# Sampling attention: keys and values prepared two sequences ahead, two of five one-hot pieces on ScalarE, and the weighing of values on VectorE

## The chip, the cores and the metric

The kernel runs on one core of one Trainium2 chip. The number compared is the device time of one execution in microseconds (us). The engines are named in the profile as PE (TensorE), ACT (ScalarE), DVE (VectorE), POOL (GpSimd) and SP (SyncE, which here only issues transfers). The kernel is a chain of seven stages (three attentions, a Fourier layer and three expert layers), one after the other on the same 32 sequences of 128 tokens by 128 features. The change touches the third stage alone, the sampling attention.

## The reference

Each token and head looks at five fractional positions of another sequence. The keys and values at the two cells around each position are gathered and mixed, the scores of the five samples go through a softmax, and the values are summed with those weights:

```python
K = jnp.einsum('bmd,ed->bme', k, Wk) + bk
V = jnp.einsum('bmd,ed->bme', v, Wv) + bv
...
x0 = jnp.floor(ix)
dx = ix - x0
...
sk = 0.5 * (w0 * _gather_pad0(Kh, i0) + w1 * _gather_pad0(Kh, i1))
sv = 0.5 * (w0 * _gather_pad0(Vh, i0) + w1 * _gather_pad0(Vh, i1))
scores = jnp.einsum('bhqd,bhqkd->bhqk', Qh / math.sqrt(HD), sk)
attn = jax.nn.softmax(scores, axis=-1)
ctx = jnp.einsum('bhqk,bhqkd->bhqd', attn, sv)
```

with 16 heads of 8 features and 5 samples per head, 80 positions per token.

## The kernel before

The stage works on one sequence b per step, 32 steps in all. Four sequences make a group, and steps come in four kinds by b mod 4. Every engine has its own program with its own order, written by hand; semaphores tie them. A wait blocks everything behind it on the same engine.

**The gather** is a product with one-hots. SP writes the 80x128 places of a sequence to HBM and reads them back broadcast to all 128 partitions (`spread_places`, five pieces of 128x2048 bf16, one for each sample). VectorE turns a piece into a one-hot by comparing it with the partition's number (`onehot`, L1055). TensorE multiplies each head's one-hot with its keys and values (`sample`, L863, 48 small matmuls a piece). Keys and values are needed to more than bf16 precision, so they are split in three bf16 parts: ScalarE copies the high part out of PSUM (`high_part`, L940), VectorE takes the rest (`rest_part`, L1050), GpSimd makes the middle and the low part (`split_kv`, L740 and L742), and SP shifts all three by one row with two transfers (`shift_kv`), for the second cell. All this is done for sequence b+1 during step b. The one-hots of b+1 are made during step b too.

**The rest of a step.** VectorE multiplies sampled keys with queries (`key_products`, L1064, one for each piece); after the fifth it makes the scores (L1070 and four short operations behind it). ScalarE takes the exponentials (L952). VectorE normalises them (`weights`, L1081, L1082, L1084). GpSimd multiplies them with the cell weights (`sample_weights`, L747) and the result with the sampled values (`weigh_values`, L756, 128x1280 f32). TensorE sums those over the ten parts (`sum_ctx`, L873, 20 matmuls), ScalarE copies the sum (`copy_ctx`, L957), and TensorE projects it (`project_out`).

**Order of a step b on ScalarE**: last `copy_values` of b-1, `copy_ctx` of b-2, `exps` of b-1, `high_part` of b+1, then `copy_values` (L946) of pieces 0 to 3 of b with `copy_qn` and `copy_rows` of b+2 between them, and, where b mod 4 is 0, `copy_q` of the next group (L922).

**Order on TensorE**: piece 0 of b, then `project_kv` of b+1 (L840, L841) and `sum_ctx` of b-2, then piece 1, `project_out` of b-2, pieces 2 to 4 with `turn_q`, `turn_rows` and, where b mod 4 is 0, `project_q` and `offsets` (L825, L826) of the next group between them; `offsets` comes before the last half of piece 4 and waits for `copy_q`. Piece n may only start when the values of piece n-4 are copied, since there are four PSUM banks for it.

**Order on VectorE**: fifth key product and scores of b-1, first key product of b, `rest_part`, a one-hot, `weights` of b-1, `update` of b-2, then key products and one-hots in turn. Where b mod 4 is 0, `cell_weights` and `wrap_turns` (eight operations, 128x320) follow, the second waiting for `offsets`; where it is 1, eleven such operations stand between the one-hots; where it is 2, one (`place_rows`).

The step of the sequence b will be measured below from the exponentials of b-1 to those of b, which are at the same place in each step. The functions:

## Time and profile before

| | us |
|---|---|
| median of 3 runs | 2919.96 (2915.26 to 2923.53) |
| the profiled execution, its own time | 2911.52 |
| its span | 2909.7 |
| busy in the span: PE, DVE, POOL, ACT | 1996.3, 1587.1, 1172.3, 926.5 |
| sampling stage, first to last sampling matmul | 405.2 to 862.3 |

The stage takes about a sixth of the span. Within it the four kinds of step repeat with 58 us for four. Idle time of an engine in a row stands behind it in square brackets, with what ended it. PEclk is the clock granted to TensorE, 1.00 being 2.4 GHz and 0.50 being 1.2 GHz.

### The profile page before, as it was taken

Reading aid. Unit: us, or ns where it says so; the run is one execution under the profiler, and the core shown is the slowest. Engines: PE = TensorE matmul, PEld = TensorE weight load, DVE = VectorE, ACT = ScalarE, POOL = GpSimd, SP = SyncE. Lnnn points to the kernel's source line nnn. Section 1 sums busy time; section 2 is a strip of 40 time slices with the busy share of each in tenths; the row PEclk is TensorE's granted clock in tenths of the full one; section 3 lists DMA queues with packets and bytes.
Section 4 is the critical chain, followed back from the end, with each engine's and each line's share of the span. In section 5 each row is a group of like instructions: output and inputs, shape, how many; then the busy total and the mean of one; then the engine's idle time right before and its main releaser. Section 6 shows DMA issues by size and latency. Waiting matters only on the chain.

```text
span 2909.7 us, 67644 instructions
## 1 busy us (share of the span) xinstructions
PE 1996.3 (69%) x21992; PEld 1611.6 (55%) x21993; DVE 1587.1 (55%) x4478; ACT 926.5 (32%) x2717; POOL 1172.3 (40%) x1231
## 2 busy tenths in 40 slices
PE   3999857887882795599999964955333275877760
PEld 2666647787772464377777753643222144766650
DVE  3666569999975334655555554445565651222225
ACT  2333212221222242356666621312222113444430
POOL 1000123333335444222222223221677763777771
PEclk9999868888885898599999975985555578898985
DMA  2000035665543122000000031112111333333326
GB/s 84 1 0 1 6 124 194 199 210 194 190 158 127 48 72 85 16 1 0 0 0 0 0 134 49 34 43 83 44 49 49 89 95 87 104 96 97 98 54 260
DMA packets 149020, 231.02 MB, mean 79 GB/s; under 512 B 32815, under 2 KB 109163, under 8 KB 147243
## 3 DMA queue, kind: packets, MB, share of 16 engines
q1 hardware_dynamic: 123747, 181.87, 19.8%
q0 software_dynamic: 25088, 46.59, 4.8%
q8 instruction: 128, 2.10, 0.3%
q14 instruction: 57, 0.47, 0.1%
HBM read 172.82 MB, written 60.02 MB: 80 GB/s over the span
## 4 chain that ended last, share of the span: by engine, by line
PE 39%; issue 19%; DVE 14%; POOL 14%; ACT 6%; DMA 4%; SPq 2%; DVEq 1%; POOLq 0%; ACTq 0%
POOL m_sorted_x L1985 8%; POOL m_y L2008 4%; ACT scratch L1435 3%; PE psum L2138 3%; PE psum L1324 2%; PE psum L2132 2%; PE psum L432 2%; PE psum L2158 2%; PE psum L1333 2%; PE psum L1349 2%; PE psum L453 2%; PE psum L1377 2%; PE psum L863 2%; DVE scratch L2477 2%; DVE scratch L1055 1%
## 5 line engine op out<-in xcount | busy, mean ns | idle before, releaser
L1985 POOL DMA_INDIRECT m_sorted_x<-scratch x352 | 342.7, 973 | 128.5 <-issue 103.7
L2454 DVE COPY scratch<-psum 88x512 f32<-88x512 f32 (+2 forms) x156 | 107.3, 688 | 419.6 <-PE psum L2145 414.1
L2008 POOL DMA_INDIRECT m_y<-xnT,scratch x224 | 220.2, 983 | 220.2 <-ACT xnT L2250 142.7
L863 PE MATMUL psum<-scratch 128*128 128x32 bf16 x7680 | 218.6, 179 | 69.7 <-issue 34.2
L1220 POOL TENSOR_TENSOR scratch<-scratch 128x1024 f32<-128x1024 f32 x64 | 121.4, 1897 | 351.9 <-DVE scratch L1268 351.9
L863 PEld LDWEIGHTS psum<-scratch 128*128 128x128 bf16 x7680 | 214.1, 97 | 79.9 <-issue 70.0
L2138 PE MATMUL psum<-scratch,xnT 128*128 x784 | 187.6, 384 | 89.1 <-issue 60.9
L2008 POOL DMA_INDIRECT m_y<-scratch x200 | 196.6, 983 | 95.8 <-issue 47.9
L1435 ACT ACTIVATE scratch<-psum,scratch 128x128 f32<-128x128 f32 x512 | 179.7, 376 | 136.1 <-DVE scratch L1261 136.1
L2138 PEld LDWEIGHTS psum<-scratch,xnT 128*128 128x128 f32 x784 | 134.8, 209 | 116.6 <-issue 106.6
L2158 PE MATMUL psum<-scratch 88*128 (+2 forms) x1248 | 174.2, 284 | 26.7 <-DVE scratch L2454 9.3
L2158 PEld LDWEIGHTS psum<-scratch 88*128 88x128 f32 (+2 forms) x1248 | 157.0, 197 | 37.3 <-issue 36.9
L1055 DVE TENSOR_SCALAR scratch<-scratch 128x2048 bf16<-128x2048 bf16 x160 | 165.6, 1047 | 13.8 <-DMA scratch<-a_places 13.4
L242 PE MATMUL psum<-consts,ln_xn 128*128 128x128 f32 x192 | 62.7, 463 | 151.1 <-DVE ln_xn L217 140.8
L1261 DVE TENSOR_REDUCE scratch<-psum 128x4 f32<-128x512 f32 x128 | 82.5, 686 | 150.5 <-PE psum L1324 150.5
L740 POOL TENSOR_TENSOR scratch<-scratch 128x256 bf16<-128x256 f32 x32 | 32.9, 1027 | 295.7 <-DVE scratch L1050 295.7
L946 ACT ACTIVATE scratch<-psum 128x256 f32<-128x256 f32 x160 | 61.5, 384 | 277.7 <-DVE scratch L1064 277.5
L2243 ACT ACTIVATE xnT<-psum 128x352 f32<-128x352 f32 (+2 forms) x156 | 79.1, 507 | 180.2 <-PE psum L2138 100.9
L242 PEld LDWEIGHTS psum<-consts,ln_xn 128*128 128x128 f32 x192 | 34.7, 184 | 178.1 <-DVE ln_xn L217 167.7
L1254 DVE TENSOR_SCALAR scratch<-psum,scratch 128x128 f32<-128x128 f32 x256 | 87.5, 404 | 46.8 <-PE psum L1349 46.8
L1435 ACT ACTIVATION_READ_ACCUMULATOR scratch<-psum,scratch 128x1 f32 x512 | 110.3, 215 | 0.0
L2050 PE MATMUL psum<-scratch,consts_bf 128*128 128x64 bf16 (+1 forms) x16 | 5.0, 314 | 150.6 <-DVE scratch L2374 150.6
(334 smaller groups left out, 4901.3 us busy)
## 6 DMA issues: line engine op xcount, KB each, us to landing
scratch<-a_places SPq DMA_DIRECT2D x160, 512.0 KB, 6.4
scratch<-m_sorted_x SPq DMA_DIRECT2D x432, 65.0 KB, 1.8
scratch<-m_y SPq DMA_DIRECT2D x16, 1024.0 KB, 5.6
scratch<-in_m_up SPq DMA_DIRECT2D x1, 5808.0 KB
m_sorted_x<-scratch POOLq DMA_INDIRECT x352
m_sorted_x<-in_m_pad SPq DMA_DIRECT2D x83, 65.0 KB, 2.5
scratch<-scratch SPq DMA_DIRECT2D x32, 168.0 KB, 2.6
scratch<-in_ctx SPq DMA_DIRECT2D x2, 2048.0 KB, 12.0
```

The lines of the kernel that those rows point to most:

```text
L242: ins = nc.tensor.transpose(core.bank[half][:, b % 2 * P:(b % 2 + 1) * P], xn[:, b * P:(b + 1) * P], core.ident)
L863: ins = nc.tensor.matmul(sampled[c % 4][:, h * 4 * DH:(h + 1) * 4 * DH], hots[b % 2][:, at:at + P], k5[:, s, :, :, h * DH:(h + 1) * DH], s ...
L1055: nc.vector.tensor_scalar(piece, piece, token, None, ALU.is_equal).then_inc(hot.sem, 1)
L1220: nc.gpsimd.tensor_tensor(rows3, rows3, share[:, at:at + 8].unsqueeze(2).to_broadcast([P, 8, P]), ALU.mult).then_inc(norm.sem, 1)
L1254: ins = nc.vector.tensor_scalar(qT[:, at:at + P], proj_bank[0][:, i * P:(i + 1) * P], gain[:, ds(col, 1)], shift[:, ds(col, 1)], ALU.mult, ...
L1261: ins = nc.vector.tensor_reduce(nm[:, heads(b, half, part)], nat_bank[part].rearrange("p (t k) -> p t k", t=4), X, ALU.max, negate=True)
L1435: ins = nc.scalar.activation(probs_of(b, half, part)[:, i * P:(i + 1) * P], nat_bank[part][:, i * P:(i + 1) * P], ACT.Exp, bias=nm[:, cols ...
L1985: nc.gpsimd.indirect_dma_start(out=sorted_x, out_offset=bass.IndirectOffsetOnAxis(ap=index[i][:, n:n + 1], axis=0), in_=staged[i][:, n * R ...
L2008: nc.gpsimd.indirect_dma_start(out=y_rows, out_offset=bass.IndirectOffsetOnAxis(ap=y_index[q][:, i:i + 1], axis=0), in_=ys[q % RING][:, i ...
L2138: ins = nc.tensor.matmul(out, lhs, up[:, ds(e * (2 * width), 2 * width)], start=True, stop=True)
L2158: ins = nc.tensor.matmul(bank[1][:, (s * PER + i) * P:(s * PER + i + 1) * P], hTs[u % 2][0:rows, j * P:(j + 1) * P], down[0:rows, ds(e * ( ...
L2454: nc.vector.tensor_copy(hTs[u % 2][0:rows], bank[6 + u % 2][0:rows, :]).then_inc(hc.sem, 1)
```

## The change

There are four buffers of keys and values instead of two, so they are projected, split and shifted for b+2 during step b. The middle part is made by ScalarE (`middle_part`) instead of GpSimd. Pieces 0 and 1 of the one-hots are made by ScalarE with two activations on each half of a piece: the square of (partition's number minus place), then relu of (1 minus square). VectorE weighs the values. The parts behind it are `squares`, `hits`, and a semaphore `hota` on which TensorE waits for pieces 0 and 1.

```diff
-    kvs = [arena.take(3 * GT, BF16) for _ in range(2)]
+    kvs = [arena.take(3 * GT, BF16) for _ in range(GB)]
...
         def split_kv(g, b):
-            p.wait_ge(kvd.sem, kvd.at(g, b + 1))
             k4 = parts(b)
-            nc.gpsimd.tensor_tensor(k4[:, 1, 0], kvr, ones[:, 0:1].to_broadcast([P, 2 * P]), ALU.mult).then_inc(kvl.sem, 1)
             p.wait_ge(kvl.sem, kvl.at(g, 2 * b + 1))
             nc.gpsimd.tensor_tensor(k4[:, 2, 0], kvr, k4[:, 1, 0], ALU.subtract).then_inc(kvl.sem, 1)
...
         def step(g, b):
+            if more(g, b + 3):
+                turn_in(g, b + 3)
             if more(g, b + 2):
-                turn_in(g, b + 2)
-            if more(g, b + 1):
-                split_kv(g, b + 1)
+                split_kv(g, b + 2)
             if b and more(g, b - 1):
                 sample_weights(g, b - 1)
-                weigh_values(g, b - 1)
...
+        def middle_part(g, b):
+            a.wait_ge(kvd.sem, kvd.at(g, b + 1))
+            nc.scalar.activation(parts(b)[:, 1, 0], kvr, ACT.Copy).then_inc(kvl.sem, 1)
+
+        def halves(b, k, half):
+            at = k * PIECE + half * (PIECE // 2)
+            return hots[b % 2][:, at:at + PIECE // 2]
+
+        def squares(g, b, k, half):
+            if half == 0:
+                a.wait_ge(landed[b % 2][k].sem, landed[b % 2][k].at(g, 16 * (b // 2 + 1)))
+            nc.scalar.activation(halves(b, k, half), halves(b, k, half), ACT.Square, bias=token, scale=-1.0) \
+                .then_inc(sq.sem, 1)
+
+        def hits(g, b, k, half):
+            a.wait_ge(sq.sem, sq.at(g, 2 * (b * BY_ACT + k) + half + 1))
+            ins = nc.scalar.activation(halves(b, k, half), halves(b, k, half), ACT.Relu, bias=ones[:, 0:1], scale=-1.0)
+            if half == 1:
+                ins.then_inc(hota.sem, 1)
...
+            if more(g, b + 2):
+                high_part(g, b + 2)
+            copy_values(g, b, 0)
             if more(g, b + 1):
-                high_part(g, b + 1)
-            copy_values(g, b, 0)
+                squares(g, b + 1, 0, 0)
+                squares(g, b + 1, 0, 1)
             copy_values(g, b, 1)
+            if more(g, b + 2):
+                middle_part(g, b + 2)
+            if more(g, b + 1):
+                hits(g, b + 1, 0, 0)
+                hits(g, b + 1, 0, 1)
...
             copy_values(g, b, 2)
+            if more(g, b + 1):
+                squares(g, b + 1, 1, 0)
+                squares(g, b + 1, 1, 1)
             if b % GB == 0 and more(g, b + 4):
                 copy_q(g, b + 4)
             copy_values(g, b, 3)
-
+            if more(g, b + 1):
+                hits(g, b + 1, 1, 0)
+                hits(g, b + 1, 1, 1)
...
             key_products(g, b, 0)
-            if more(g, b + 1):
-                rest_part(g, b + 1)
-                onehot(g, b + 1, 0)
+            if more(g, b + 2):
+                rest_part(g, b + 2)
             if b:
                 weights(g, b - 1, c)
...
+            if b:
+                key_products(g, b, 1)
+                weigh_values(g, b - 1)
             for k in range(1, NK):
-                if k < NK - 1:
+                if k < NK - 1 and not (b and k == 1):
                     key_products(g, b, k)
-                if more(g, b + 1):
+                if k >= BY_ACT and more(g, b + 1):
                     onehot(g, b + 1, k)
```

On ScalarE, the loop's step with b mod 4 equal to 1. Before, from the exponentials on (`att_nms` is the semaphore of the scores, `att_nat` that of the key products, `att_aon` that of the weighed values):

```order
L952 ACTIVATE scratch<-scratch 128x80 [waits att_nms]
L937 REGISTER_ALU
L939 REGISTER_ALU [waits att_pj]
L940 ACTIVATE scratch<-psum 128x256 [waits att_av]
L944 REGISTER_ALU
L946 ACTIVATE scratch<-psum 128x256 [waits att_aon,att_nat]
L944 REGISTER_ALU
L946 ACTIVATE scratch<-psum 128x256 [waits att_aon,att_nat]
L931 REGISTER_ALU
L932 REGISTER_ALU [waits a1_rtt]
L933 ACTIVATE scratch<-psum 80x128 [waits a1_stored]
```

And now, from the first copy of values on (L965 is `copy_values`, L952 the squares, L943 `middle_part`, L957 the hits, L932 `copy_rows`):

```order
L965 ACTIVATE scratch<-psum 128x256 [waits att_aon,att_nat]
L951 REGISTER_ALU
L952 ACTIVATE scratch<-scratch 128x1024 [waits a1_landed00]
L952 ACTIVATE scratch<-scratch 128x1024
L963 REGISTER_ALU
L965 ACTIVATE scratch<-psum 128x256 [waits att_aon,att_nat]
L943 ACTIVATE scratch<-scratch 128x256 [waits att_kvc]
L956 REGISTER_ALU
L957 ACTIVATE scratch<-scratch 128x1024 [waits a1_sq]
L956 REGISTER_ALU
L957 ACTIVATE scratch<-scratch 128x1024 [waits a1_sq]
```

Two long activations and a copy now stand ahead of the middle part, and two more ahead of `copy_rows`.

On GpSimd, a step of the loop before (`att_kvc` is the rest made by VectorE, `att_qm_p` the normalised exponentials, `att_nmc` the sample weights):

```order
L735 ISA [waits att_pj]
L735 COPY scratch<-ctxT 128x128
L738 REGISTER_ALU
L740 TENSOR_TENSOR scratch<-scratch 128x256 [waits att_kvc]
L741 REGISTER_ALU
L742 TENSOR_TENSOR scratch<-scratch 128x256 [waits a1_kvl]
L745 REGISTER_ALU
L747 TENSOR_TENSOR scratch<-scratch 128x160 [waits att_qm_p]
L754 REGISTER_ALU [waits att_nmc]
L756 TENSOR_TENSOR scratch<-scratch 128x1280 [waits att_aoc,att_mx]
```

And now (L743 subtracts for the low part, L748 is `sample_weights`):

```order
L736 REGISTER_ALU
L738 ISA [waits att_pj]
L738 COPY scratch<-ctxT 128x128
L742 REGISTER_ALU
L743 TENSOR_TENSOR scratch<-scratch 128x256 [waits a1_kvl]
L746 REGISTER_ALU
L748 TENSOR_TENSOR scratch<-scratch 128x160 [waits att_qm_p]
```

The subtraction for the low part still stands ahead of the sample weights, but `a1_kvl` is now raised by ScalarE's middle part.

On VectorE, a stretch of a step now, behind `rest_part`; L1123 to L1126 normalise, L1140 is the update of x, L1106 a key product, L1133 `weigh_values`:

```order
L1123 TENSOR_REDUCE scratch<-scratch 128x16 [waits att_nmt]
L64 REGISTER_ALU
L1124 RECIPROCAL scratch<-scratch 128x16 [waits att_chain]
L64 REGISTER_ALU
L1126 SCALAR_TENSOR_TENSOR scratch<-scratch 128x80 [waits att_nmc,att_chain]
L1140 ISA [waits att_yd]
L1140 TENSOR_TENSOR x<-x,psum 128x128
L1101 REGISTER_ALU
L1106 TENSOR_TENSOR scratch<-psum,scratch 128x256 [waits att_av]
L1132 REGISTER_ALU [waits att_mx,att_nmc]
L1133 TENSOR_TENSOR scratch<-scratch 128x1280 [waits att_aoc]
```

`weigh_values` waits there for `att_nmc`, the sample weights, and everything behind it on VectorE (two key products and three one-hots, then the scores) waits with it.

## Rows read from the trace of the kernel before

**Rows 1.** windows, one per step: length, busy PE PEld DVE ACT POOL, PEclk, DMA, GB/s

```profile
573.20:586.40 13.20, 10.10 (x237) 9.54 (x236) 11.37 (x22) 2.72 (x10) 5.47 (x5) 0.87 0.68 221
586.40:602.00 15.60, 15.38 (x373) 14.56 (x369) 14.20 (x28) 3.60 (x12) 5.49 (x5) 1.00 0.74 258
602.00:619.50 17.50, 10.60 (x211) 9.92 (x207) 16.36 (x32) 2.81 (x10) 5.28 (x5) 0.71 0.51 174
619.50:631.50 12.00, 11.27 (x301) 10.94 (x298) 11.34 (x22) 3.16 (x10) 5.71 (x5) 1.00 0.44 139
```

**Rows 2.** timeline (start us, us) of the step of 619.5 to 631.5

```profile
619.48 0.27 ACT L952 ACTIVATE scratch<-scratch 128x80 f32<-128x80 f32 x1 [0.20 <-DVE scratch L1076]
...
620.16 0.43 DVE L1050 TENSOR_TENSOR scratch<-psum,scratch 128x256 f32<-128x256 f32 x1 [0.33 <-ACT scratch L940]
...
621.86 0.67 DVE L1084 SCALAR_TENSOR_TENSOR scratch<-scratch 128x80 f32<-128x80 f32 x1
...
624.21 2.52 DVE L1055 TENSOR_SCALAR scratch<-scratch 128x2048 bf16<-128x2048 bf16 x1
...
626.97 1.40 DVE L1055 TENSOR_SCALAR scratch<-scratch 128x2048 bf16<-128x2048 bf16 x2
...
628.74 1.49 DVE L1070 TENSOR_REDUCE scratch<-scratch 128x160 f32<-128x1280 f32 x1
...
631.50 0.27 ACT L952 ACTIVATE scratch<-scratch 128x80 f32<-128x80 f32 x1 [1.12 <-DVE scratch L1076]
```

**Rows 3.** groups of instructions inside the stage: busy, mean ns

```profile
L1055 DVE TENSOR_SCALAR scratch<-scratch 128x2048 bf16<-128x2048 bf16 x160 | 165.6, 1047 | 13.8 <-DMA scratch<-a_places 13.4
...
L756 POOL TENSOR_TENSOR scratch<-scratch 128x1280 f32<-128x1280 f32 x31 | 80.2, 2588 | 5.9 <-POOL scratch L747 5.3
...
L742 POOL TENSOR_TENSOR scratch<-scratch 128x256 bf16<-128x256 f32 x31 | 21.6, 696 | 2.4
...
L747 POOL TENSOR_TENSOR scratch<-scratch 128x160 f32<-128x160 f32 x31 | 16.9, 545 | 10.4 <-DVE scratch L1084 10.4
...
L735 POOL COPY scratch<-ctxT 128x128 f32 x24 | 16.8, 702 | 0.0
```

**Rows 4.** groups of instructions over the whole run, other lines with similar work

```profile
L516 ACT ACTIVATE scratch<-psum 128x512 f32<-128x512 f32 x128 | 69.6, 596 | 76.6 <-PE psum L437 76.6
...
L2204 ACT ACTIVATE scratch<-scratch 128x1024 f32<-128x1024 f32 x8 | 8.4, 1057 | 40.3 <-DMA m_sorted_x<-scratch 40.3
...
L922 ACT ACTIVATE scratch<-psum,scratch 128x512 f32<-128x512 f32 x8 | 5.5, 688 | 5.1 <-PE psum L819 5.1
...
L2477 DVE TENSOR_TENSOR scratch<-scratch 128x1024 f32<-128x1024 f32 x16 | 19.5, 1220 | 37.5 <-DMA scratch<-m_y 37.5
```

**Rows 5.** timeline, ScalarE, two activations of 1024 elements back to back

```profile
888.89 1.99 ACT L2204 ACTIVATE scratch<-scratch 128x1024 f32<-128x1024 f32 x2
```

**Rows 6.** timeline, the step after 644.10, TensorE at full clock

```profile
650.14 0.43 PE L825 MATMUL psum<-scratch 128*128 128x80 f32 x2
...
654.73 2.39 PE L873 MATMUL psum<-consts,scratch 128*128 128x128 f32 x20
...
657.26 0.27 ACT L957 ACTIVATE scratch<-psum 128x128 f32<-128x128 f32 x1
```

**Rows 7.** timeline, the same products at the lower TensorE clock

```profile
672.05 1.20 PE L840 MATMUL psum<-scratch 128*128 128x256 f32 x2
...
673.90 3.45 PE L873 MATMUL psum<-consts,scratch 128*128 128x128 f32 x20
```

**Rows 8.** timeline, the start of the stage

```profile
365.06 2.73 POOL L729 MEMSET scratch<- 128x1536 bf16 x2
...
368.13 2.03 POOL L230 TENSOR_TENSOR ln_rstd<-ln_moments,consts 128x4 f32<-128x4 f32 x2 [0.34 <-DVE ln_moments L210]
```

**Rows 9.** timeline, the exponentials of the last steps

```profile
842.83 0.27 ACT L952 ACTIVATE scratch<-scratch 128x80 f32<-128x80 f32 x1 [0.76 <-DVE scratch L1076]
...
857.13 0.26 ACT L952 ACTIVATE scratch<-scratch 128x80 f32<-128x80 f32 x1
```

More of the change, by code:

```diff
@@ L651, in stage_attention1 @@
     PIECE = H * P
+    BY_ACT = 2
     SCALE = 0.5 / DH ** 0.5
@@ L695, in stage_attention1 @@
     kvl = core.counter("a1_kvl", 2 * GB)
-    kvx = core.counter("a1_kvx", 32 * GB)
+    kvx = [core.counter(f"a1_kvx{i}", 16 * GB) for i in range(2)]
     kzero = core.sem("a1_kzero")
@@ L801, in sp @@
         spread_places(0, 0)
+        shift_kv(0, 1)
         spread_places(0, 1)
@@ L889, in step @@
                 sample(g, b * OCTS + m)
-                if m == 1 and more(g, b + 1):
-                    project_kv(g, b + 1)
+                if m == 1 and more(g, b + 2):
+                    project_kv(g, b + 2)
                 if m == 1 and b >= 2:
@@ L907, in pe @@
         project_kv(0, 0)
+        project_kv(0, 1)
         turn_q(0, 0)
@@ L985, in act @@
         copy_rows(0, 1)
+        for k in range(BY_ACT):
+            for half in range(2):
+                squares(0, 0, k, half)
+            for half in range(2):
+                hits(0, 0, k, half)
         step(0, 0)
@@ L1129, in dve @@
         rest_part(0, 0)
+        rest_part(0, 1)
         wrap_rest(0, 0, c)
@@ L1133, in dve @@
         place_rows(0, 0)
-        for k in range(NK):
+        for k in range(BY_ACT, NK):
             onehot(0, 0, k)
```

50 lines of the change are left out of this document (31 added, 19 removed).

## The prediction

> **What bounds the kernel now.** I looked at the third stage only, as nothing else changes. First the windows cut at the exponentials, one for each kind of step [rows 1]. Four steps take 13.2, 15.6, 17.5 and 12.0 us (b mod 4 of 3, 0, 1 and 2), 58.3 together. VectorE is busy 11.4, 14.2, 16.4 and 11.3 us of them, TensorE 10.1, 15.4, 10.6 and 11.3, ScalarE only about 3 and GpSimd 5.5. So VectorE sets the pace in steps 1 and 2, VectorE and TensorE together in step 0. The reader should see next why VectorE is so busy: a one-hot takes 0.75 us when alone, as the pair in 1.40 shows, but 2.52 when `weigh_values` runs on GpSimd [rows 2], and its mean is 1.05 against 2.59 for the weighing [rows 3].
>
> **The change, part by part, in a light step** (b mod 4 = 2, exponentials at 0, 12.0 us before [rows 2]).
>
> *VectorE's own work.* Two one-hots go, each 0.65 from start to start (1.40 less 0.75): -1.3. The long one-hot shrinks from 2.52 to 0.75: -1.8. The third operation of `weights` (L1084) takes 0.67 us beside GpSimd's subtraction [rows 2]; alone it should take about 0.24 (my estimate from the shorter of its like, and a loss of at most 0.67 if it is wrong): -0.4. `weigh_values` is new here. The nearest rows are 1.22 us for 1024 elements with two SBUF inputs [rows 4] and 1.49 for a reduction over the same 1280 [rows 2]; scaled by length the first gives 1.22 x 1280/1024 = 1.52 at most. I take 1.45 from start to start. Sum: 12.0 - 1.3 - 1.8 - 0.4 + 1.45 = 9.95 us, if VectorE waits for nothing.
>
> *The wait it gets.* In the old step the third one-hot starts 4.73 us after the exponentials (624.21 - 619.48). Without the two one-hots before it (-1.3), the stretch of L1084 (-0.4) and one key product (about -0.3) VectorE stands at `weigh_values` at 2.7 us. It needs the sample weights, which GpSimd makes after the low part, which needs ScalarE's middle part, which now stands behind two squares. No activation of this form is in the trace. A copy of 1024 f32 takes 1.057 us, two in a row 1.99, so 0.94 from start to start [rows 4, 5]. A per-partition bias costs 0.09 (L922 against L516, 0.688 and 0.596 for 512 elements [rows 4]). So one lasts about 1.15; the distance from one to the next lies between 0.94 and 1.15, and I take 1.04, since the pair shows that about 0.11 overlaps. ScalarE then runs: exponentials 0, high part 0.2, copy 0.45, squares 0.7 and 1.75, copy 2.8, middle part 3.1, done 3.5. GpSimd subtracts (0.70) and makes the weights (0.55) [rows 3]: 3.55 to 4.8. VectorE starts weighing at 4.85 instead of 2.7: 2.2 us idle. Light step: 9.95 + 2.2 = 12.15 us. What is queued behind it is all that is left of the step, scores included, and ScalarE's next exponentials wait for those. For the next kv nothing is late: they are two steps ahead.
>
> *ScalarE.* It was busy 3.2 us [rows 1]. It gets 8 x 1.04 = 8.3 and the middle part, 0.3: 11.8 us. Its third copy also waits for a key product that now stands behind the weighing. So it is nearly full as well, and finishes a hair before VectorE. One-hots 0 and 1 of b+1 are needed by TensorE in step b+1 only; hidden while this sum stays under 12.1, and each further 0.1 us for an activation costs 0.8 a light step.
>
> *The Trainium skill* ("ScalarE: Activation LUTs", Rules for kernel authors) says that relu, products and sums belong on VectorE, up to about three times faster per element in bf16. Here the trace makes it worse: 0.65 us against four activations, 4.2 us, for one piece. By the rule alone the stage would be bound by ScalarE; that is the second rival below.
>
> *Removing the wait for the shift.* TensorE waited for shifted keys in some steps. VectorE hides that in all kinds but 3, which was 13.2 (12.0 of work). Now 12.15: this is the gain, about -1.0.
>
> *Step 1* (eleven more VectorE operations, 17.5 us). One of them was stretched by the weighing as the one-hot is in step 2, so the same exchange holds: 17.5 + 0.15 = 17.6.
>
> *Step 0.* `offsets` starts 6.0 us after the exponentials before (650.14, they being at 644.1) and the next copy of the context, which stands ahead of the exponentials on ScalarE, comes 7.1 us after it (657.26) [rows 6]: `offsets`, half a piece, the next piece 0, `project_kv`, `sum_ctx`. It was hidden under VectorE's 15.6. Now `copy_q`, for which `offsets` waits, stands on ScalarE behind both hits of piece 0 and both squares of piece 1: middle part 3.1, hits 3.4 and 4.45, `copy_qn` 5.5, `copy_rows` 5.8, copy 6.7, squares 7.0 and 8.1, `copy_q` 9.1, done 9.8 (0.69 [rows 4]). So `offsets` starts at 9.85, and the exponentials follow at 9.85 + 7.1 + 0.2 = 17.15. VectorE (waiting for `offsets` too) would be there at 17.0. Also, TensorE stands still before it, for `copy_qn` and for `copy_q`. A stall of TensorE in step 1 is followed by the lower clock (granted 0.71 over that step [rows 1]), where `sum_ctx` takes 3.45 instead of 2.39 us [rows 6, 7]. Bounds for this: 0 and about 2 us (that 1.06, and as much for the rest). I take 1.0: 18.15 against 15.6, +2.5. Here the change loses most.
>
> *Sum for four steps*: 12.15 + 12.15 + 18.15 + 17.6 = 60.05 against 58.3, +1.75; six such groups +10.5.
>
> *Ends of the stage.* At the start GpSimd zeroes four buffers, not two, before the layer norm's L230, which already waited for nothing but 0.34 us on VectorE; two take 2.73 [rows 8], so +2.4. The stage's first wrap on VectorE now has a second `rest_part` in its way, with a `project_kv` (about 1.9 at the lower clock: L840 alone 1.20 [rows 7]), a high part (0.4) and itself (0.4) before it: +2.9. ScalarE makes both first pieces before step 0, 4 x 1.04 each where a one-hot took 0.75, but steps wait for later things too: +2.6, between 0 and 7. Together +7.9. At the end no one-hots or middle part follow: step 30, 14.3 us before [rows 9], should take what ScalarE needs, about 10.2: -4.1; the last weighing is 2.4 to 2.6 on GpSimd [rows 3] and 1.5 on VectorE: -0.9. The other odd steps -0.5.
>
> Total 10.5 + 7.9 - 4.1 - 0.9 - 0.5 = **+12.9 us** on the profiled execution, 2911.5 to 2924.4 us. The median of the runs is 8.4 above that execution, so I add the same to it: **2933 us**.
>
> **Rivals.** A measurement here tells about 0.3%, 9 us.
>
> 1. *Faster: VectorE finds the weights ready.* If they are there by 2.7 us after the exponentials, or VectorE is late by other things, the 2.2 us vanish: light steps fall to ScalarE's 11.2 (-1.0 each of two, its third copy no longer waiting), step 1 to 15.4 (-2.2), step 0 to 17.4 (-0.7). That is -4.9 a group, -30 in all with the rest: 2903. For it: VectorE's sum is 9.95. Against: GpSimd's order puts the subtraction first, and the squares would have to take under 0.2 us each. Chance 0.15.
> 2. *ScalarE is the bound*: no overlap, 1.15 from one to the next. Its light step becomes 12.7, step 0 +0.6, step 1 +0.2: +2 a group, 2946. Chance 0.13.
> 3. *The weighing is held up by GpSimd.* The copy of the next context (`turn_in`, mean 0.70 [rows 3]) starts just when VectorE starts weighing. The trace shows a one-hot held for 1.8 us by GpSimd [rows 2]; for a product it can cost up to 0.7 a step, 31 steps, +20: 2953. The Trainium skill ("SBUF — State Buffer", on the shared port pair) states that a VectorE instruction with two SBUF inputs does contend with a reading GpSimd one, and that the loser is blocked fully. I expect the short copy to be over early. Chance 0.07.
> 4. *As forecast, but TensorE keeps its clock and activations follow at 0.94*: step 0 -1.4, light steps -0.2, step 1 -0.2: -2 a group, 2921, no change that can be told. Chance 0.20.
>
> My forecast has the remaining 0.45. Its own range is 2926 to 2941. To hold 8 in 10 I leave out most of rival 1 and part of 3: 2908 to 2952. Faster by over 0.3% (below 2911): rival 1 and a little, 0.17. Within: rival 4 and a little, 0.23. Slower (above 2929): 0.60.
>
> **What the new profile would show.** One-hots on VectorE all near 0.75 us and a weighing near 1.49. VectorE idle some 2 us before the weighing, ended by GpSimd's sample weights. Activations of 1024 at 1.1 to 1.2 us, ScalarE busy near 11.8 of a light step's 12.1. Step 0 of 17 to 19 us with `offsets` some 9.9 after the exponentials; step 1 near 17.6. First exponentials some 8 us later. It is wrong if VectorE does not wait at the weighing, or step 0 stays near 15.6.

## The result

| | before | after |
|---|---|---|
| median, us | 2921.7 (2915.3 to 2926.3, 4 runs) | 2953.9 (2951.8 to 2961.9, 4 runs) |
| ratio, 95% interval | | 1.0117 [1.0089, 1.0145] |
| span of the profiled execution | 2909.7 | 2950.8 |
| from the stage's first memset to its last update of x | 510.5 | 542.9 |

The change makes the kernel slower by 1.2%, about 34 us. The forecast was +12.9 us, 2933 us with a range up to 2952. The direction was right, and so were two of the places where time would be lost, kind 0 and the start. A loss in kind 1 was not foreseen, and two gains that were forecast, in kind 3 and at the end, hardly came.

The stage accounts for 32.4 us. The profiled executions differ by 8.7 us more in stages that are the same. That is the ordinary spread: over all the kernels below, the stage begins 365 to 372 us after the start of the span, and what follows it lasts 2033 to 2042 us. So I compare within the stage, by the starts of the exponentials of consecutive steps. "Kind" is b mod 4; the lengths are means over steps 2 to 25, six of each kind.

| | forecast, change | measured, before to after | six of them: forecast, measured |
|---|---|---|---|
| kind 2 | +0.15 | 12.02 to 12.07 | +0.9, +0.3 |
| kind 3 | -1.05 | 12.81 to 12.89 | -6.3, +0.5 |
| kind 0 | +2.55 | 15.65 to 18.54 | +15.3, +17.3 |
| kind 1 | +0.1 | 17.52 to 18.55 | +0.6, +6.2 |
| start, to the first exponentials | +7.9 | 63.2 to 71.9 | +8.7 |
| step 1, steps 26 to 31 and the tail | -5.5 | | -0.6 |
| sum | +12.9 | | +32.4 |

### The profile page after: what moved, and what is told of

Same layout as the page of the kernel before. It is cut to its first block, busy times and chain, and to the rows that moved or that the text cites. A ratio compares the mean times of both kernels' runs of the same rounds, so it can differ in the third digit from the quotient of the medians.

```text
span 2950.8 us, 68065 instructions
## 1 busy us (share of the span) xinstructions
PE 2012.5 (68%) x21992; PEld 1620.7 (55%) x21993; DVE 1525.2 (52%) x4446; ACT 1192.2 (40%) x3005; POOL 1047.2 (35%) x1169
## 4 chain that ended last, share of the span: by engine, by line
PE 37%; issue 27%; POOL 13%; DVE 10%; ACT 6%; DMA 3%; SPq 2%; DVEq 1%; POOLq 0%; ACTq 0%
POOL m_sorted_x L2039 7%; POOL m_y L2062 3%; PE psum L2192 3%; ACT scratch L1489 3%; PE psum L1378 2%; PE psum L432 2%; PE psum L2186 2%; PE psum L2212 2%; PE psum L1387 2%; PE psum L453 2%; PE psum L1403 2%; PE psum L1431 2%; DVE scratch L2531 2%; PE psum L2199 1%; PE psum L415 1%
## 5 line engine op out<-in xcount | busy, mean ns | idle before, releaser
L861 PE MATMUL psum<-scratch 128*128 128x32 bf16 x7680 | 218.6, 179 | 83.5 <-issue 53.7
L861 PEld LDWEIGHTS psum<-scratch 128*128 128x128 bf16 x7680 | 214.6, 98 | 95.4 <-issue 80.3
L743 POOL TENSOR_TENSOR scratch<-scratch 128x256 bf16<-128x256 f32 x32 | 21.2, 662 | 449.4 <-ACT scratch L943 449.4
L952 ACT ACTIVATE scratch<-scratch 128x1024 bf16<-128x1024 bf16 x128 | 139.7, 1144 | 8.3 <-DMA scratch<-a_places 8.3
L957 ACT ACTIVATE scratch<-scratch 128x1024 bf16<-128x1024 bf16 x128 | 139.8, 1146 | 0.0
L2304 ACT ACTIVATE xnT<-psum,scratch 128x128 f32<-128x128 f32 x224 | 64.0, 368 | 110.5 <-POOLq L2052 81.5
## 6 DMA issues: line engine op xcount, KB each, us to landing
scratch<-in_ctx SPq DMA_DIRECT2D x2, 2048.0 KB, 11.7
```

The lines of the kernel that those rows point to most:

```text
L861: ins = nc.tensor.matmul(sampled[c % 4][:, h * 4 * DH:(h + 1) * 4 * DH], hots[b % 2][:, at:at + P], k5[:, s, :, :, h * DH:(h + 1) * DH], s ...
L952: nc.scalar.activation(halves(b, k, half), halves(b, k, half), ACT.Square, bias=token, scale=-1.0) \
L957: ins = nc.scalar.activation(halves(b, k, half), halves(b, k, half), ACT.Relu, bias=ones[:, 0:1], scale=-1.0)
```

## The profile after

The windows of four steps in a row, kinds 0, 1, 2 and 3, with the columns of [rows 1]:

```profile
544.60:562.30 17.70, 13.94 (x292) 12.88 (x289) 12.68 (x27) 11.80 (x21) 1.36 (x3) 0.90 0.74 266
562.30:581.20 18.90, 12.40 (x278) 11.84 (x275) 14.03 (x30) 11.19 (x19) 1.36 (x3) 0.73 0.46 153
581.20:593.30 12.10, 10.61 (x286) 10.20 (x283) 9.02 (x20) 11.23 (x21) 1.36 (x3) 1.00 0.28 75
593.30:606.10 12.80, 11.03 (x267) 10.55 (x264) 9.38 (x20) 10.91 (x18) 1.36 (x3) 0.87 0.68 221
```

Against [rows 1] VectorE has lost 1.5 to 2.3 us of work a step, GpSimd 4, and ScalarE has gained 8. By the means above, no kind has become shorter.

The step of kind 2, with the timeline of VectorE, ScalarE and GpSimd. It answers to [rows 2]:

```profile
583.51 0.42 DVE L1106 TENSOR_TENSOR scratch<-psum,scratch 128x256 f32<-128x256 f32 x1
586.00 1.49 DVE L1133 TENSOR_TENSOR scratch<-scratch 128x1280 f32<-128x1280 f32 x1 [2.08 <-POOL scratch L748]
...
588.74 1.41 DVE L1097 TENSOR_SCALAR scratch<-scratch 128x2048 bf16<-128x2048 bf16 x2
```

```profile
581.90 2.20 ACT L952 ACTIVATE scratch<-scratch 128x1024 bf16<-128x1024 bf16 x2
583.98 0.39 ACT L965 ACTIVATE scratch<-psum 128x256 f32<-128x256 f32 x1
584.24 0.43 ACT L943 ACTIVATE scratch<-scratch 128x256 bf16<-128x256 f32 x1
```

```profile
584.75 0.64 POOL L743 TENSOR_TENSOR scratch<-scratch 128x256 bf16<-128x256 f32 x1 [17.50 <-ACT scratch L943]
585.35 0.53 POOL L748 TENSOR_TENSOR scratch<-scratch 128x160 f32<-128x160 f32 x1
```

VectorE (L1133, the weighing) stands still 2.08 us, where the forecast had 2.2. The chain is the forecast one: ScalarE's middle part L943 at 584.24, then GpSimd's low part L743, then the sample weights L748. In the stage these waits occur 30 times and add up to 70.3 us. That is idle time of VectorE, and not what the kernel would win without it.

The groups of the whole stage give the two prices that no row of before had:

```profile
L957 ACT ACTIVATE scratch<-scratch 128x1024 bf16<-128x1024 bf16 x128 | 139.8, 1146 | 0.0
L952 ACT ACTIVATE scratch<-scratch 128x1024 bf16<-128x1024 bf16 x128 | 139.7, 1144 | 8.3 <-DMA scratch<-a_places 8.3
...
L1097 DVE TENSOR_SCALAR scratch<-scratch 128x2048 bf16<-128x2048 bf16 x96 | 69.7, 747 | 12.5 <-DMA scratch<-a_places 12.2
L1133 DVE TENSOR_TENSOR scratch<-scratch 128x1280 f32<-128x1280 f32 x32 | 47.9, 1498 | 70.3 <-POOL scratch L748 70.3
```

An activation of 1024 takes 1.15 us and the next one starts after 1.04 (a pair takes 2.18 to 2.20), a one-hot takes 0.75 and a weighing 1.50: all within 0.05 of the estimates.

Kind 0, TensorE's timeline, beside [rows 6]:

```profile
550.51 1.12 PE L813 MATMUL psum<-xnT,scratch 128*128 x2 [2.30 <-ACT scratch L927]
551.47 1.36 PE L861 MATMUL psum<-scratch 128*128 128x32 bf16 x48
554.29 0.45 PE L819 MATMUL psum<-scratch 128*128 128x80 f32 x2 [1.46 <-ACT scratch L921]
...
559.75 2.39 PE L871 MATMUL psum<-consts,scratch 128*128 128x128 f32 x20
```

`offsets` (L819) starts 9.74 us after the exponentials (544.55), forecast 9.85, because it waits for `copy_q` (L921), and TensorE has stood still for `copy_qn` (L927) before.

Kind 1 is what the forecast lacked. TensorE's timeline from 571 us, and ScalarE's at its end:

```profile
571.44 0.32 PE L861 MATMUL psum<-scratch 128*128 128x32 bf16 x5 [3.88 <-issue]
574.37 1.31 PE L861 MATMUL psum<-scratch 128*128 128x32 bf16 x43 [2.62 <-issue]
575.51 1.20 PE L834 MATMUL psum<-scratch 128*128 128x256 f32 x2
...
577.36 3.64 PE L871 MATMUL psum<-consts,scratch 128*128 128x128 f32 x20
```

```profile
579.63 0.24 DVE L1118 TENSOR_TENSOR scratch<-scratch 128x80 f32<-128x80 f32 x1
```

```profile
581.04 0.28 ACT L976 ACTIVATE scratch<-psum 128x128 f32<-128x128 f32 x1 [3.43 <-PE psum L871]
581.21 0.26 ACT L971 ACTIVATE scratch<-scratch 128x80 f32<-128x80 f32 x1
```

"issue" means that TensorE waited for nothing that the profile shows. VectorE has the scores of the step that began at 562.35 ready at 579.87, but the exponentials (L971) stand on ScalarE behind the copy of the context (L976), which waits until 581.04 for `sum_ctx` (L871). That sum follows two stalls of 6.5 us together, and takes 3.64 us at the lower clock (granted 0.73 over the step).

In the trace of before two waits stand at the same place, ahead of the products of [rows 7]:

```profile
667.80 0.45 PE L863 MATMUL psum<-scratch 128*128 128x32 bf16 x10 [3.64 <-DMA scratch<-scratch]
671.02 1.20 PE L863 MATMUL psum<-scratch 128*128 128x32 bf16 x38 [2.77 <-issue]
```

Only the second is of the same sort. The first is put down to the shift of the keys and values, which the change did away with as a wait; a stall of the other sort may be hidden under it. VectorE's 17.5 us cover both.

The pair of "issue" stalls stands in steps 5, 9, 13, 17 and 21, where TensorE's loop jumps back. Those took 18.1 to 19.1 us. Step 25 is of the same kind, but the loop ends there without a jump: it has no such stall and took 17.55.

## The experiments

Three theories after the result: **A**, GpSimd's order (low part ahead of the sample weights) makes VectorE wait; **B**, `copy_qn` and `copy_q` stand too far back on ScalarE; **C**, the pair of stalls in TensorE's program, at the jump of its loop, costs a microsecond in kind 1. The ratio is to the kernel before, run on the same chip.

| kernel | median us | ratio, 95% interval | stage, us | first exponentials | kinds 1, 2, 3, 0 |
|---|---|---|---|---|---|
| before | 2917 to 2922 | 1 | 510.5 | 63.2 | 17.52, 12.02, 12.81, 15.65 |
| after | 2953.9 | 1.0117 [1.0089, 1.0145] | 542.9 | 71.9 | 18.55, 12.07, 12.89, 18.54 |
| e1, A mended | 2940.5 | 1.0082 [1.0065, 1.0099] | 531.2 | 71.7 | 18.21, 10.95, 13.01, 18.47 |
| e2, C mended | 2947.1 | 1.0104 [1.0087, 1.0121] | 536.6 | 71.6 | 17.54, 12.36, 12.82, 18.53 |
| e3, before with C | 2917.2 | 0.9996 [0.9985, 1.0008] | 510.9 | 65.2 | 17.45, 12.38, 12.74, 15.64 |
| e4, B mended | 2928.3 | 1.0035 [1.0021, 1.0049] | 521.1 | 69.3 | 17.54, 12.09, 12.67, 16.35 |
| e5, A B C | 2914.6 | 0.9996 [0.9987, 1.0006] | 502.4 | 70.8 | 15.80, 11.83, 13.30, 15.46 |
| e6, kv ahead alone | 2927.4 | 1.0028 [1.0014, 1.0042] | 517.8 | 70.6 | 17.52, 12.25, 12.50, 16.27 |
| e7, e6 and VectorE weighs | 2955.8 | 1.0126 [1.0108, 1.0143] | 547.8 | 70.9 | 18.72, 13.36, 13.05, 18.04 |
| e8, one piece on ScalarE | 2943.4 | 1.0093 [1.0069, 1.0117] | 537.2 | 72.2 | 18.52, 12.73, 12.73, 17.39 |
| e9, e7 with A | 2923.8 | 1.0022 [1.0011, 1.0032] | 512.5 | 70.5 | 17.44, 11.67, 12.70, 15.95 |
| e10, e5, other start | 2913.0 | 0.9986 [0.9972, 1.0000] | 503.2 | 71.1 | 15.80, 11.92, 12.92, 15.71 |
| e11, e10, exponentials first | 2914.6 | 0.9988 [0.9977, 0.9999] | 503.0 | 71.5 | 15.96, 10.96, 12.71, 16.64 |
| e12, e9, start and exponentials | 2925.8 | 1.0028 [1.0016, 1.0041] | 519.0 | 70.8 | 17.31, 12.01, 12.86, 16.13 |
| e13, e10, start orders | 2912.9 | 0.9974 [0.9964, 0.9985] | 503.3 | 67.7 | 15.79, 11.84, 13.37, 15.96 |
| e14, only SyncE's order | 2913.9 | 0.9985 [0.9974, 0.9996] | 506.8 | 69.7 | 15.79, 11.63, 13.96, 15.68 |
| e15, A B | 2919.4 | 0.9996 [0.9983, 1.0009] | 514.1 | 71.6 | 17.21, 11.01, 13.65, 15.87 |
| e16, e13, exponentials first | 2912.6 | 0.9974 [0.9960, 0.9988] | 502.4 | 67.8 | 15.95, 10.97, 12.96, 16.62 |

"First exponentials" counts from the stage's first memset. The last three columns are from one traced execution each. Two of the kernels start the stage with the same program but for TensorE's loop, before and e3, and their first exponentials are 2.0 us apart, so differences of that size in one trace are weak evidence (after, e1 and e2 agree within 0.3). Where two rows come from different chips, I compare their ratios.

**One order at a time.**

```diff
# e1, GpSimd's step
-            if more(g, b + 2):
-                split_kv(g, b + 2)
             if b and more(g, b - 1):
                 sample_weights(g, b - 1)
+            if more(g, b + 2):
+                split_kv(g, b + 2)
```

> The changed kernel with one swap on GpSimd: the sample weights of b-1 stand ahead of the subtraction for the low part of b+2. Theory A (VectorE waits in front of the weighing because GpSimd waits for ScalarE's middle part): the 2.1 to 2.7 us of idle ahead of the weighing nearly vanish; steps of kind 2 go from 12.07 to 11.3 to 11.9 us (ScalarE's own work is then the bound), kind 1 from 18.6 to about 17, in all 12 to 35 us faster than the changed kernel, 2919 to 2942. Rival (ScalarE or TensorE sets the pace in every kind, the idle time of VectorE is only where its slack shows): the idle time moves to another instruction and the time stays within 5 us of the changed kernel.

The waits at the weighing fall from 70.3 to 3.7 us in the stage, and the step of kind 2 falls by 1.1 us to 10.95, in which ScalarE has no idle time left. GpSimd and VectorE in this run:

```profile
576.14 0.54 POOL L748 TENSOR_TENSOR scratch<-scratch 128x160 f32<-128x160 f32 x1 [14.97 <-DVE scratch L1126]
577.65 1.14 POOL L743 TENSOR_TENSOR scratch<-scratch 128x256 bf16<-128x256 f32 x1 [0.97 <-ACT scratch L943]
```

```profile
576.41 0.41 DVE L1106 TENSOR_TENSOR scratch<-psum,scratch 128x256 f32<-128x256 f32 x1
576.80 1.49 DVE L1133 TENSOR_TENSOR scratch<-scratch 128x1280 f32<-128x1280 f32 x1
```

The weights are ready at 576.68 and VectorE goes straight on. Kind 1 was expected near 17 and came at 18.21, and kind 0 hardly moves: something else ends them. So of 70.3 us of waiting only 11.7 us of the stage come back, 0.35% of the kernel by the ratios.

```diff
# e4, ScalarE's step (copy_rows and the copies of values keep their places)
+            if b % 2 == 0 and more(g, b + 2):
+                copy_qn(g, b + 2)
             if more(g, b + 1):
                 hits(g, b + 1, 0, 0)
...
+            if b % GB == 0 and more(g, b + 4):
+                copy_q(g, b + 4)
             copy_values(g, b, 2)
             if more(g, b + 1):
                 squares(g, b + 1, 1, 0)
```

> The changed kernel with two copies earlier on ScalarE: that of the turned queries ahead of both hits of piece 0, that of the next group's queries ahead of the squares of piece 1. Theory B (kind 0 is late because the offsets wait for this copy): the offsets start some 7 us after the exponentials instead of 9.9, kind 0 falls from 18.5 to about 16.2 us, six times, 12 to 15 us faster than the changed kernel. Rival (ScalarE's own sum bounds kind 0, order is indifferent): kind 0 stays near 18.

The largest single gain, 0.82% or 24 us, 21.8 in the stage. In a step of kind 0 that starts at 540.70:

```profile
544.58 1.12 PE L813 MATMUL psum<-xnT,scratch 128*128 x2 [0.23 <-ACT scratch L927]
...
547.28 0.45 PE L819 MATMUL psum<-scratch 128*128 128x80 f32 x2 [0.18 <-ACT scratch L921]
```

`offsets` now starts 6.6 us after the exponentials, and the two waits of 2.30 and 1.46 are 0.23 and 0.18. Kind 1 is back at 17.54 too, with the stall still in it (3.22 and 2.61 us): TensorE is no longer late when it comes to it, `sum_ctx` is over at 573.06, and VectorE's scores are what the exponentials of 574.34 wait for. So theory B carries part of what I had put under C.

```diff
# e2 (and e3 on the kernel before): TensorE's program of the stage, last line
-        run_lagged(step, t)
+        for g in range(G - 1):
+            for b in range(2, GB + 2):
+                step(g, b)
+        for b in range(GB + 2, 2 * GB + 2):
+            step(G - 2, b)
```

> The changed kernel with TensorE's loop over groups of the sampling stage written out straight, so that TensorE never jumps back there. Theory C (the two stalls of 3.9 and 2.6 us at the first sampled piece behind the jump are the loading of code, they make TensorE late and bring the lower clock): these two stalls vanish, kind 1 falls from 18.6 to 17.6 us as forecast, six or seven groups, 6 to 12 us faster than the changed kernel. Rival D (TensorE stands there for want of one-hots, or behind transfers, and the jump is chance): stalls and time stay. The stall of 1.6 us in kind 3 may stay or move under both.

> The kernel before, with TensorE's loop written out in the same way. It has the same pair of stalls (3.7 and 2.3 us) at its jump. Theory C with VectorE as the bound of kind 1 in the kernel before: they vanish and kind 1 stays at 17.5 us; the time stays within 4 us of before. If instead the stalls cost the kernel before as much as the changed one, it becomes 6 to 12 us faster, and they do not explain why the forecast of kind 1 was short.

Kind 1 goes to 17.54 in e2, the pair of stalls is gone, and TensorE's "issue" waits before L861 in the stage fall from 53.7 to 19.2 us. (All its waits there fall only from 83.5 to 73.0, since TensorE now waits 3.9 us for ScalarE's hits; that comes behind `sum_ctx` and delays no exponentials.) `sum_ctx` in these steps takes 2.39 us again, and the granted clock over such a step is 0.88 instead of 0.73. The gain of the whole kernel, 0.13%, is less than the 6 to 12 us expected, and the intervals of e2 and after overlap; what shows it is kind 1 in the trace.

On the kernel before the same edit leaves the time as it was (0.9996). It was not quite the test that was expected: the 2.3 to 2.8 us of "issue" go, but the wait for the shift stays, 2.5 to 4.5 us. VectorE covers both.

The Trainium skill ("Runtime: NRT & Kernel Launch", Instruction fetch mechanics) states that a taken branch to code outside of the part that is held ready forces a fetch before execution can go on, and that kernels therefore prefer unrolling. The trace agrees that a jump is followed by a stall, 3.9 and 2.6 us here; whether it costs time depends on who covers it.

**One part of the change at a time.** e6 leaves only the four buffers with `project_kv` two ahead and the middle part on ScalarE. All one-hots are VectorE's again and `weigh_values` GpSimd's. e7 gives the weighing to VectorE. e8 is the changed kernel with one piece on ScalarE.

```diff
# e6 and e7; e6 also has weigh_values in GpSimd's step
-    BY_ACT = 2
+    BY_ACT = 0
...
+            if more(g, b + 1):
+                onehot(g, b + 1, 0)
# e8
-    BY_ACT = 2
+    BY_ACT = 1
```

> One part of the change alone: keys and values two sequences ahead in four buffers, middle part on ScalarE. All five one-hots on VectorE again, weighing on GpSimd again. Theory of the prediction: the shift is no longer waited for, which is worth at most 1 us in a step of kind 3 and nothing in others, and the start of the stage costs 5 us more (two more buffers to zero, a second rest_part): 2915 to 2924, no change that can be told. Rival: projecting two ahead changes when TensorE stands still, and step 0 and 1 move by over 1 us each: 2930 or more.

> The changed kernel without its one-hots on ScalarE: keys and values two ahead, VectorE weighs, VectorE makes all five pieces. If the squares ahead of the middle part and of copy_q are the whole cost, then VectorE's sum sets a light step: 12.15 less the 2.2 us of waiting plus 1.3 for two one-hots = 11.25 us, step 0 about 15.8, step 1 about 17.3 us, and the kernel takes 2912 to 2918 us. If GpSimd's order alone made VectorE wait, the wait at the weighing stays over 1 us a step and the kernel takes 2925 or more.

> The changed kernel with one piece of one-hots on ScalarE instead of two. The squares of piece 0 still stand ahead of the middle part, so VectorE still waits at the weighing, about 1.9 us, and a light step stays at 12.0. copy_q comes 2.1 us earlier (no squares of piece 1 ahead of it), so step 0 shortens from 18.5 to about 16.5 us. ScalarE is busy 7.6 instead of 11.8 us. About 2938 us. If a full ScalarE were the cause rather than its order, light steps fall to 11.3 too and the kernel comes to 2925.

e6 is 0.3% slower, 3 us over the range expected: the start is 7.3 us longer, kind 3 gains only 0.3, kind 0 loses 0.6. e7 is the surprise. Of its two cases the second came: it takes 2955.8 us, and not the 2912 to 2918 of the squares as the whole cost. With no square anywhere on ScalarE, VectorE still waits:

```profile
566.37 0.38 ACT L960 ACTIVATE scratch<-psum 128x256 f32<-128x256 f32 x1 [2.26 <-DVE scratch L1093]
566.65 0.41 ACT L938 ACTIVATE scratch<-scratch 128x256 bf16<-128x256 f32 x1
```

```profile
565.92 0.42 DVE L1093 TENSOR_TENSOR scratch<-psum,scratch 128x256 f32<-128x256 f32 x1
568.39 1.49 DVE L1120 TENSOR_TENSOR scratch<-scratch 128x1280 f32<-128x1280 f32 x1 [2.05 <-POOL scratch L746]
```

The middle part (L938) stands behind ScalarE's second copy of values, which waits for VectorE's key product 1, the last operation before the weighing. So VectorE waits for a chain that it releases itself, 566.34 to 568.39, and it is nearly as long without squares in it. In e7 it is 2.05 us in every kind; after, it is 2.08 in kind 2 and mostly 2.4 in the other three. All waits at the weighing make 59.5 us in e7 and 70.3 after. The prediction had named the squares ahead of the middle part. They fill the time and account for some 11 of the 70 us, but the rest is there without them; GpSimd's order is the cause.

The move of the weighing costs 28 us (e6 to e7). The first piece on ScalarE then brings 12 (e7 to e8). The second seems to take part of it back: the stage is 5.7 us longer, the ratio 0.24% higher (e8 to after), though the two intervals overlap. Kind 2 falls by 0.65 us with each piece, 13.36, 12.73, 12.07, what the prediction counted for a one-hot. But with the second piece kind 0 grows from 17.39 to 18.54, as its squares stand ahead of `copy_q`. e8 came 5 us above its expectation, kind 2 at 12.73 where I had 12.0, and kind 0 at 17.39 where I had 16.5.

**Mended together.** e9 is e7 with the diff of e1, e5 the changed kernel with the three diffs, e15 without that of TensorE's program.

> The run with all five one-hots on VectorE (2955.8 us), with one order mended: GpSimd makes the sample weights ahead of the low part. If GpSimd's order is what made VectorE stand still 2.0 us before each weighing (59.5 us in 30 steps), also without squares on ScalarE, the light step of 13.36 us falls to 11.3, four steps from 63.2 to 56 or 57, and the kernel takes 2905 to 2915 us. If the squares or a full ScalarE were the cause, nothing much changes: 2945 or more.

> The changed kernel with all three orders mended at once: GpSimd makes the sample weights before the low part, ScalarE copies the query projections before the hits and squares, TensorE's program of the stage is straight code. If the three costs are separate, they add: 34 us of loss less 13, 25 and 7 gives about 2909 us, under the kernel before. If each only uncovers the next (TensorE at its lower clock, the one-hots' DMA), steps stay at about 17.5, 11, 12.7 and 16 us (kinds 1, 2, 3, 0), 57.2 together against 62.0 of the changed kernel, six groups 29 us, so 2922 to 2926. I expect the second, 2920, with light steps of kind 2 near 11.0.

> The changed kernel with sample weights first and early query copies, and with TensorE's program as a loop again: against the run with all three (2914.6 us) it shows what the jump costs when nothing else is late. If the jump's stall (3.9 and 2.6 us in the changed kernel) is then on the path, steps of kind 1 are 1 to 2 us longer than 15.8 and the kernel takes 2923 us; if VectorE hides it, as in the kernel before, it takes 2915.

e9 takes 1.0%, 30 us, off e7 with one swapped pair of lines, and its waits at the weighing make 4.6 us instead of 59.5, which settles A. Its median is still 9 us over the range expected: kind 2 came at 11.67 instead of 11.3, and kinds 3 and 1 hardly under those of the kernel before. e5 is equal to the kernel before by its ratio (its traced stage is 8.1 us shorter, which the times do not show), and 1.2% under after. In the stage the three single gains (11.7, 6.3 and 21.8 us) make 39.8, and e5 gains 40.5: they add, if not in the same steps, for A's gain in kind 2 is smaller (11.83) and kind 1 falls further (15.80). By its median e5 lies between the two cases expected, 2909 and 2920. Against it, e15 tells what the jump costs once VectorE is quick. In the trace kind 1 takes 17.21 instead of 15.80, and the stage 11.7 us more; by the ratios (both 0.9996) no difference can be told. So that price stays open: nothing by the ratios, whose intervals leave some 5 us either way, and 8.5 us by the six steps of kind 1 in one trace. That of the jump in the changed kernel itself is e2's, 0.13% or 4 us by ratios that overlap, and 6.3 in the stage.

**The start, and the exponentials' place.**

```diff
# e10, on e5
-        for t in kvs:
+        for t in kvs[:2]:
             nc.gpsimd.memset(t, 0.0).then_inc(kzero, 1)
         fns["pool"](p)
+        for t in kvs[2:]:
+            nc.gpsimd.memset(t, 0.0).then_inc(kzero, 1)
...
# and VectorE's one-hot for pieces 0 and 1 of sequence 0, instead of ScalarE's eight activations
# e11, on e10; e12 has it, and e10's memsets, on e9
-            if b >= 2:
-                copy_ctx(g, b - 2)
             if b and more(g, b - 1):
                 exps(g, b - 1)
+            if b >= 2:
+                copy_ctx(g, b - 2)
```

> The kernel with all three orders mended (2914.6 us), with another start of the stage: GpSimd zeroes the third and fourth buffer behind the layer norm instead of ahead of it, and VectorE makes all five one-hots of the first sequence. If the zeroing costs 2.4 to 2.7 us and the eight activations ahead of TensorE's first samples some 5 us, the first exponentials come 7 to 8 us earlier and the kernel takes 2907 us. If the start is bound by the second rest_part and the DMA of the places instead, 2912 or more.

> The same as the one with the other start, and ScalarE makes the exponentials ahead of the copy of the context, which waits for sum_ctx of TensorE (26.3 us of such waits in the stage). If the wait only stood in the way of the exponentials, steps of kind 3 fall from 13.3 to about 11.8, kind 2 and 0 by 0.5: some 15 to 20 us less, 2890 us. If TensorE is the bound of these steps by its own work and its lower clock, the wait moves to TensorE's output projection and the time stays within 5 us of the run with the other start.

> The kernel with all five one-hots on VectorE and the sample weights first, with the third and fourth buffer zeroed behind the layer norm and the exponentials ahead of the copy of the context. VectorE's own work then sets the light steps (11.3 us) and TensorE's program keeps its jump. If ScalarE's one-hots bring nothing once VectorE doesn't stand still, it is within 10 us of the run with ScalarE's pieces and the same two edits, about 2900 us; if the 1.3 us a step that they take off VectorE count, it is 30 us slower than that one.

e10 fails its expectation: the first exponentials don't come earlier. Taken from the groups up to 440 us, first of e5 and then of e10:

```profile
L217 DVE TENSOR_SCALAR ln_xn<-x,ln_moments,ln_rstd 128x128 f32 x32 | 9.6, 347 | 6.2 <-POOL ln_rstd L230 4.1 <-PE psum L242 1.8 <-issue 0.3
```

```profile
L217 DVE TENSOR_SCALAR ln_xn<-x,ln_moments,ln_rstd 128x128 f32 x32 | 11.3, 456 | 4.1 <-PE psum L242 1.9 <-POOL ln_rstd L230 1.8 <-issue 0.3
```

The zeroing no longer holds up the layer norm (4.1 to 1.8 us), but most of that comes back, as VectorE's L217, some of them now beside the zeroing, take 456 instead of 347 ns in the mean. TensorE's first samples start 4.1 us earlier, and then wait: ScalarE stands at the squares of sequence 1 for the landing of their places, 3.4 us, with `copy_qn` behind them, and TensorE waits 6.6 us for that.

e11: kind 2 is steady at 10.96, kind 0 is 0.9 longer, and the time is the same. TensorE's output projection now waits 26 us in the stage for the copy of the context, where it waited 0.7 in e10. The wait was moved.

e12 is 11 us slower than e11, but not by ScalarE's pieces alone: e11 has TensorE's program straight and e12 keeps the loop. The closer pair is e15 and e9, both with the loop and with A. There the pieces on ScalarE (with their early query copies) bring 0.26%, 8 us, by the ratios, while the traces show a stage 1.6 us longer. What they bring once the orders are right is not settled.

```diff
# e13 and e16; e14 has the first swap alone
         spread_places(0, 0)
-        shift_kv(0, 1)
         spread_places(0, 1)
+        shift_kv(0, 1)
...
         rest_part(0, 0)
-        rest_part(0, 1)
         wrap_rest(0, 0, c)
...
         place_rows(0, 0)
+        rest_part(0, 1)
```

> The run with the other start (2913.0 us) once more, with two orders mended at the start of the stage: SyncE issues the places of the second sequence ahead of the shift of its keys, as in the kernel before, and VectorE makes the second rest_part behind place_rows (with the second middle part behind the copies of the rows on ScalarE). If the start's 8 us are these two orders, the first pieces go out 2.8 us earlier, the second ones 2 more, and the first exponentials come 66 us after the stage's first memset instead of 71: 2908 us. If the start is bound by something else (TensorE's second project_kv at its lower clock, the squares that wait for a landing), less than 2 us: 2912.

> Only SyncE's order of these two: the places of the second sequence ahead of the shift. The first exponentials come 2 us earlier (69 us after the memset), by the 2.0 us that the second store of places lost in the changed kernel beside the first. If the transfers of the second sequence's places are not waited for at the start, nothing.

> The run with the two orders mended at the start, and the exponentials ahead of the copy of the context. The latter changed nothing in another run (2914.6 against 2913.0 us), so this one should be within 3 us of its sibling without it, about 2909 us; it would be 5 us or more under it if light steps of 10.96 us are kept and step 0 doesn't lengthen.

SyncE's queue, after and then e13 (start us, time to issue):

```profile
409.08 2.46 SPq L784 DMA_DIRECT2D scratch<-a_places  x5
...
420.30 2.57 SPq L784 DMA_DIRECT2D scratch<-a_places  x5
```

```profile
407.20 2.53 SPq L786 DMA_DIRECT2D scratch<-a_places  x5
409.78 0.65 SPq L782 DMA_DIRECT2D a_places<-scratch  x1
417.97 2.52 SPq L786 DMA_DIRECT2D scratch<-a_places  x5
```

Counted from the stage's first memset, the first pieces (the five transfers of L784 or L786) go out after 40.7 us in the changed kernel and 37.2 in e13, the second ones after 51.9 and 47.9.

Of the start's 8.7 us, SyncE's order gives back 1.4 (71.1 to 69.7) and the second `rest_part` 2.0 (to 67.7), in one trace each. The latter was a term of the prediction, with 2.9; the former was not in it at all. Some 4.5 us are left, or 2.5 against the start of e3, which has the start of the kernel before and took 65.2. They are not settled. The 66 us and 2908 us expected of e13 were not reached (67.7 and 2912.9).

e13 and e16 are the fastest versions, 0.26% under the kernel before. Their intervals end below 1, though the gain is less than the 0.3% that the prediction called telling.

## Why the prediction missed

*Right.* The light step of kind 2, 12.07 against 12.15, with its wait (2.1 against 2.2). The prices of the new operations. ScalarE nearly full, 11.2 of 12.1 us (11.8 forecast). Kind 0, 18.54 against 18.15, with `offsets` at 9.74, and e4 confirms the late query copies as the cause.

*Right by luck.* The length of the wait at the weighing was right, but its reason only in part. The forecast put it down to the squares, and said that they would have to take under 0.2 us each for it to vanish; e7 has none and waits 2.05 us, since ScalarE's second copy waits for VectorE's own key product. The start came near as a sum, 8.7 against 7.9. But e10 takes out two of its terms, the zeroing (2.4) and ScalarE's first pieces (2.6), and the first exponentials come no earlier, while SyncE's order was no term at all.

*Kind 1, +1.03 instead of +0.1: 5.6 of the 19.5 us missed.* The step "the same exchange holds: 17.5 + 0.15 = 17.6" looked at VectorE alone. TensorE was idle in that step already, and I read its low busy share as slack. It was a stall that VectorE covered by a little. The change kept VectorE as long and made TensorE later, for ScalarE's query copies, and the sum at the lower clock became the end of the step. e2 and e4 each give 17.54, and so does step 25, which has no jump.

*Kind 3, +0.08 instead of -1.05: 6.8 us.* Two faults. The 13.2 of [rows 1] was one of the longer ones of its kind; the mean is 12.81. And the gain from "removing the wait for the shift" was taken to leave VectorE as the bound. In the changed kernel that step ends on TensorE again, without the shift:

```profile
599.10 2.42 PE L861 MATMUL psum<-scratch 128*128 128x32 bf16 x87 [1.77 <-issue]
601.35 1.20 PE L834 MATMUL psum<-scratch 128*128 128x256 f32 x2
...
603.20 2.71 PE L871 MATMUL psum<-consts,scratch 128*128 128x128 f32 x20
```

```profile
605.07 0.24 DVE L1118 TENSOR_TENSOR scratch<-scratch 128x80 f32<-128x80 f32 x1
...
605.95 0.28 ACT L976 ACTIVATE scratch<-psum 128x128 f32<-128x128 f32 x1 [0.94 <-PE psum L871]
```

The scores are there at 605.31, the copy of the context 0.64 later: a stall of 1.77 us in the middle of straight code, and products at the lower clock behind it. e6 shows what two sequences ahead bring here by themselves: 0.3 us.

*The end, -0.6 instead of -5.5: 4.9 us.* Step 30 came at 11.49, not 10.2, a gain of 2.8 us instead of 4.1. Step 27, of kind 3, took 13.92 instead of 12.34 and step 29 11.98 instead of 11.50, which gave back 2.1. The shorter last weighing shows as 0.1 of its 0.9. The sum by steps was not carried past the regular part.

*Kind 0, 2.0 us, and the start, 0.8 us,* are the rest, less 0.6 in kind 2.

*The rivals.* Rival 1 (weights ready in time) did not occur by itself; e1 brings it about. Its light step was sound, 10.95 against 11.2. Its other terms were not: it had 17.4 for step 0 and 15.4 for step 1, and e1 has 18.47 and 18.21. Kind 1 falls to 15.80 only with A, B and C mended (e5). Rival 2 (no overlap of activations) is refuted by the pairs of 2.2 us. Rival 3 (the weighing held up by GpSimd) did not occur: GpSimd's copy takes 0.29 us and ends as the weighing begins, which takes 1.50. In e1 GpSimd's low part does run beside the weighing, and it is GpSimd's operation that is held, 1.14 instead of 0.64 us, while the weighing keeps its 1.49. Rival 4 had TensorE at full clock and activations every 0.94 us: granted were 0.73 in kind 1, and the distance is 1.04.

## What to carry to other kernels

A long operation moved to the busiest engine waits in that engine's order for everything ahead of its inputs on three other queues. Follow those queues, and place what it needs first; here one swapped pair of lines was worth 30 us in one version (e7) and 10 in another (after). When an engine's low busy share is counted as slack, look at what its idle time is: a stall at a jump plus the lower clock behind it is not slack, and the little by which another engine covers it is soon spent. Take the length of a step from all of its kind, not from one.

## What the runs showed of the hardware

- In the changed kernel TensorE has two stalls after the jump of its loop, 3.8 to 4.0 and 2.4 to 2.7 us in five steps (3.2 to 4.3 and 2.3 to 2.7 in e4 and e15). With the loop written out (e2), and in the one step of that kind without a jump, they are not there. There is a third in straight code, 1.6 to 2.1 us in the steps of kind 3; its cause is open.
- An in-place activation of 1024 bf16 with a per-partition bias takes 1.144 us as Square and 1.146 as Relu, with 1.04 from one to the next. The Trainium skill ("ScalarE: Activation LUTs", What ACT_TABLE_LOAD costs) gives about 280 ns and 0.833 ns an element, which makes an estimate of 1.133 us, and about 93 ns of overlap between neighbours; the trace agrees.
- VectorE and GpSimd slow each other in both directions: a one-hot on VectorE 2.52 instead of 0.75 us beside GpSimd's weighing [rows 2], GpSimd's subtraction 1.14 instead of 0.64 beside VectorE's weighing, and the layer norm's L217 456 instead of 347 ns in the mean with GpSimd's zeroing moved behind the norm (e10 against e5). The weighing itself keeps its 1.49 us beside the subtraction.
